# Both directions of the relative shift on one DMA queue: SyncE issues the write of unit n, then the read of unit n-2

**Trace summary.** How to read it: one execution, slowest core, us unless ns; L and a number is a source line. 1 busy time by engine, 2 the same in 40 slices (tenths; PEclk the granted TensorE clock), 3 DMA queues, 4 the chain that set the end, 5 groups by cost and what they waited for, 6 DMA issues and landing times.

```text
span 1453.5 us, 41653 instructions
## 1 busy us (share of the span) xinstructions
PE 1441.7 (99%) x16170; PEld 977.4 (67%) x16170; DVE 1357.5 (93%) x3489; ACT 1226.6 (84%) x1365; POOL 754.8 (52%) x753
## 2 busy tenths in 40 slices
PE   8999999999999999999999999999999999999999
PEld 4566666666676666766666676666766666666666
DVE  6899999999999999999999999999999999999996
ACT  5688888888888898888888888888888888888874
POOL 5575555555655565454655555566554645543410
PEclk9999999999999999999999999999999999999999
DMA  5999999999999999999999999999999999999992
GB/s 197 385 399 394 383 404 386 389 391 379 409 377 399 394 386 397 377 399 383 397 398 373 408 376 397 397 377 407 382 391 392 384 398 380 394 380 389 396 397 108
DMA packets 80867, 550.41 MB, mean 379 GB/s; under 512 B 9376, under 2 KB 10528, under 8 KB 15136
## 3 DMA queue, kind: packets, MB, share of 16 engines
q1 hardware_dynamic: 43376, 278.61, 49.5%
q10 hardware_dynamic: 37296, 269.15, 47.9%
HBM read 274.57 MB, written 273.15 MB: 377 GB/s over the span
## 4 chain that ended last, share of the span: by engine, by line
PE 95%; DMA 2%; ACT 1%; DVE 1%; issue 0%; SPq 0%; ACTq 0%
PE ps_pt L853 35%; PE ps_av L867 19%; PE ps_pos L829 14%; PE ps_job L756 12%; PE ps_job L720 4%; PE ps_job L710 3%; PE ps_job L735 2%; PE ps_con L841 1%; PE ps_job L731 1%; DMA shift<-pos_sb 1%; ACT pt_sb L514 1%; PE ps_job L743 1%; PE ps_job L726 1%; DMA sc_sb<-shift 1%; DMA heads<-in_pe_t 0%
## 5 line engine op out<-in xcount | busy, mean ns | idle before, releaser
L673 DVE CUSTOM_DVE_ANT_0 sc_sb<-ps_con,sc_sb 128x512 f32<-128x512 f32 x1024 | 661.9, 682 | 65.0 <-PE ps_con L841 61.5
L500 ACT COPY pos_sb<-ps_pos 128x1024 f32<-128x1024 f32 x510 | 518.0, 1016 | 180.4 <-PE ps_pos L829 169.4
L681 DVE TENSOR_SCALAR sc_sb<-sc_sb,nmax 128x512 f32<-128x512 f32 x1024 | 629.2, 646 | 0.1
L853 PE MATMUL ps_pt<-c_sb,sc_sb 128*128 128x128 f32 x4048 | 553.5, 280 | 2.5 <-ACT pt_sb L514 1.5
L514 ACT ACTIVATE pt_sb<-ps_pt 128x1024 f32<-128x1024 f32 x506 | 519.1, 1026 | 20.1 <-PE ps_pt L853 18.8
L853 PEld LDWEIGHTS ps_pt<-c_sb,sc_sb 128*128 128x128 f32 x4048 | 433.9, 141 | 127.1 <-issue 93.2
L867 PE MATMUL ps_av<-pt_sb,v_sb 128*9 128x128 f32 x8192 | 319.9, 274 | 0.1
L867 PEld LDWEIGHTS ps_av<-pt_sb,v_sb 128*9 128x9 f32 x8192 | 172.8, 90 | 184.4 <-issue 182.2
L841 PE MATMUL ps_con<-k_stack,q_stack 26*128 26x512 f32 x1024 | 267.5, 496 | 1.8 <-DVE nmax L673 1.5
L396 POOL CAST h<-act_sb 128x512 fp32r<-128x512 f32 x128 | 78.1, 610 | 360.7 <-ACT act_sb L473 357.4
L829 PE MATMUL ps_pos<-p_stack,q_stack 26*128 26x512 f32 x1024 | 259.6, 496 | 1.2 <-ACT pos_sb L500 0.9
(11 more groups left out here) (116 smaller groups left out, 1015.8 us busy)
## 6 DMA issues: line engine op xcount, KB each, us to landing
shift<-pos_sb SPq DMA_DIRECT2D x256, 1026.0 KB, 9.3
sc_sb<-shift ACTq DMA_DIRECT2D x256, 1024.0 KB, 9.8
x_sb<-in_x SPq DMA_DIRECT2D x16, 256.0 KB, 11.8
out<-x_sb SPq DMA_DIRECT2D x15, 256.0 KB, 10.5
c_sb<-in_consts ACTq DMA_DIRECT2D x1, 288.0 KB, 6.8
sc_sb<-in_wp SPq DMA_DIRECT2D x1, 256.0 KB, 5.8
sc_sb<-in_stack_w ACTq DMA_DIRECT2D x1, 256.0 KB, 5.5
heads<-in_pe_t SPq DMA_DIRECT2D x1, 256.0 KB, 6.9
```

Source lines behind the costliest of these rows:

```text
L500: act.copy(to, ps_pos[:, :, :]).then_inc(s_pe, 1)
L673: dve.tensor_tensor_reduce(sc_sb[:, m % N_SC, t, :], ps_con[:, k, :], sc_sb[:, m % N_SC, t, :], -SCALE, 3.4e38, ALU.add, ALU.min, nmax[:, ...
L681: dve.tensor_scalar(sc_sb[:, m % N_SC, t, :], sc_sb[:, m % N_SC, t, :], nmax[:, m % N_SC, t:t + 1], None, ALU.subtract).then_inc(s_sub, 1)
L853: last = pe.transpose(pt_banks(k)[:, j % 2, t * P:(t + 1) * P], sc_sb[:, u % N_SC, t, j * P:(j + 1) * P], id_sb)
```

**Starting point.**

| | us |
|---|---|
| median of 3 runs (lowest to highest) | 1458.08 (1455.66 to 1462.42) |
| the profiled execution: span | 1453.5 |
| PE busy | 1441.7 (99%) |
| DVE busy | 1357.5 (93%) |
| ACT busy | 1226.6 (84%) |
| POOL busy | 754.8 (52%) |
| DMA, packets of SyncE's and ScalarE's queue (q1 and q10), share of 16 engines' span | 49.5% and 47.9% |
| DMA, mean rate | 379 GB/s |

**Task.**

```python
def _relative_shift(pos_score):
    B, Hh, S1, S2 = pos_score.shape
    padded = jnp.concatenate([jnp.zeros((B, Hh, S1, 1), pos_score.dtype), pos_score], axis=-1)
    padded = padded.reshape(B, Hh, S2 + 1, S1)
    return padded[:, :, 1:].reshape(B, Hh, S1, S2)

xn = _layernorm(x)
x = x + attention(xn) + mlp(xn)        # mlp: three +-1 matrices with relu between them

# in attention(x), which normalizes again and forms q, k, v and p = pe @ Wp:
content = jnp.einsum('bihd,bjhd->bhij', q + u_bias, k)
pos = _relative_shift(jnp.einsum('bihd,jhd->bhij', q + v_bias, p))
attn = jax.nn.softmax((content + pos) * scale, axis=-1)
head = jnp.einsum('bhij,bjhd->bihd', attn, v).reshape(B, S, Dm)
return head @ Wo + bo
```

**Patch.** SyncE issues the reads as well. In its step n it issues the write of unit n-1 and behind it the read of unit n-3, which is two units older than that write, with the waits that ScalarE had ahead of the read. ScalarE's loop issues no reads any more; the helper `half_of` goes with them.

```diff
-    SHIFT_H = 8
+    READ_LAG = 2
...
@@ block.sync, for n in STEPS, after the write of unit(n, 1)
                     sp.dma_start(chunks(shift[u % N_SHIFT]),
                                  pos_sb[:, u % N_POS].rearrange("p t c -> p (t c)")) \
                       .then_inc(s_out_w[u % N_POS], 16)
+                v = unit(n, 1 + READ_LAG)
+                if v is not None:
+                    sp.wait_ge(s_out_w[v % N_POS], 16 * (v // N_POS + 1))
+                    wait(sp, s_pt, 2 * (v - N_SC + 1))
+                    if v == N_SC - 1:
+                        sp.wait_ge(s_whl, 1)
+                        sp.wait_ge(s_job, max(job(n, 0, GROUPS - 1) for n in ("PG", "QG")))
+                    sp.dma_start(sc_sb[:, v % N_SC].rearrange("p t c -> p (t c)"),
+                                 chunks(shift[v % N_SHIFT, S:S + S * S])) \
+                      .then_inc(s_in[v % N_SC], 16)
...
@@ block.scalar, for h in HALVES
-                u, i = half_of(h, SHIFT_H)
-                if i == 0:
-                    act.wait_ge(s_out_w[u % N_POS], 16 * (u // N_POS + 1))
-                    wait(act, s_pt, 2 * (u - N_SC + 1))
-                    if u == N_SC - 1:
-                        act.wait_ge(s_whl, 1)
-                        act.wait_ge(s_job, max(job(n, 0, GROUPS - 1) for n in ("PG", "QG")))
-                    act.dma_start(sc_sb[:, u % N_SC].rearrange("p t c -> p (t c)"),
-                                  chunks(shift[u % N_SHIFT, S:S + S * S])) \
-                       .then_inc(s_in[u % N_SC], 16)
```

More of the change, by code:

```diff
@@ L235, in unit @@
             return n - lag if 0 <= n - lag < UNITS else None
-        def half_of(h, lag):
-            k = h - lag
-            return divmod(k, 2) if 0 <= k < 2 * UNITS else (None, None)
         def blocks(h, lag):
```

**Predicted.** TensorE was taken to set the pace, with the DMA limit close by; one queue's 5.55 us a unit, 0.08 to 0.09 above the pace, added about 22 us over 256 units to 1458: 1480 us, range 1453 to 1525.

**Outcome.** Run time stayed within half a per cent, down by 0.27%.

| | before | after |
|---|---|---|
| median, us (20 runs each) | 1457.83 | 1453.63 |
| span of the profiled execution, us | 1453.5 | 1451.2 |
| PE busy, us | 1441.7 | 1439.9 |
| mean DMA rate, GB/s | 379 | 379 |

The ratio of after to before is 0.9973, 95% interval 0.9961 to 0.9985: a gain of 0.3%, small but outside the noise, and nothing of the 22 us that were forecast as a loss. One run of the changed kernel took 1542.60 us in a slower state of the chip and is left out of the ratio. The quickest runs of the two kernels are equal, 1453.01 and 1452.98 us; the others reach 1464.87 us before and 1455.71 after.

What follows compares the result with a forecast made beforehand.

Steps and rivals of the forecast that it cites:

- the 22 us that were forecast as a loss: Whole run: 256 units, each 0.08 to 0.09 us above the pace, add about 22 us to 1458.
- TensorE sets the pace, and the change can act only through the DMA: Stretch 700 to 756: matmuls fill all 56.00 us, and read issues taken from ScalarE (0.52 us each, 256) buy nothing.
- One queue would need 5.55 us a unit, more than the pace of 5.47: The one queue after the change: 2.50 + 2.97 + 0.08 = 5.55 us a unit, 0.08 to 0.09 above the pace.
- The reads' 353 GB/s: Reads on a queue nearly alone on the engines: 353 GB/s at a share of 0.94, 2.97 us a unit.
- The writes' 420: Writes on a queue nearly alone on the engines: 420 GB/s, 2.50 us a unit.
- The loss at each change of direction: Between writes and reads on the one queue: some loss may come on top of 5.55 us; no size given.
- The other side that the forecast named: A steadily fed queue reads at 376 GB/s, a unit needs 5.37 us, time stays 1458 us; chance of same 0.42.
- The DMA engines are as full as TensorE, by a share of 1.01: Stretch 700 to 756: DMA share 1.01 at 396 GB/s, so both limits lie close together.
- Order and issue times hardly move: Shift's DMAs: a read already leaves 0.5 us after a write; a write lands 9.3 us after issue, about two units before its read.

**Why the prediction was wrong.**

**TensorE sets the pace, and the change can act only through the DMA: right.** Before and after, 95 and 96% of the chain that ended last is TensorE, and matmuls fill 1337.70 and 1338.53 us of the same 1340. Taking 256 read issues off ScalarE gave it nothing to do sooner: it idles 169.4 us for TensorE before its copies in the one and 172.3 in the other.

**One queue would need 5.55 us a unit, more than the pace of 5.47: wrong, and this is the step that failed.** The forecast took a rate for each direction from the edges of the run (writes 420 GB/s from the first one, 2.50 us; reads 353 from the last ones, 2.97 us) and laid the two end to end. With the shift's DMAs alone on the chip, one queue alternating writes and reads moved 414 to 417 GB/s, 5.05 us for the 2.10 MB of a unit. With 0.03 MB of x and out at the same rate, a unit takes about 5.13 us.

- The reads' 353 GB/s is the term that was mis-sized. It came from a tail where little work was left: reads alone, steadily fed, moved 422, which is 2.49 us a unit instead of 2.97.
- The writes' 420 came from one single write, and that it served was luck: writes alone, four in flight, moved 335, but in the mix they weren't slow. In the trace of that run a write's packet (8208 bytes on one DMA engine) took 395 ns in the mean with writes alone and 318 ns on the alternating queue, where a read's packet took 317.
- Laying the two end to end was sound with the right rates: 1.051/0.420 + 1.049/0.422 = 4.99 us against 5.05 measured. The loss at each change of direction that the forecast allowed for on top is thus small, 0.06 us a unit by these rates.

**The main cause of what was measured** is thus that one queue can carry more than TensorE's pace asks for: alone on the chip 414 GB/s or more, against 391 GB/s in the kernel. So the change leaves the bound alone. The changed kernel's waits say the same: VectorE waited 1.8 us in all for reads, ScalarE never for a write's landing, and SyncE 1018.1 us for ScalarE's copies before it could write. What the queue could carry at most beside the computation was not measured. The other side that the forecast named (the tail lacked work, TensorE goes on setting the pace, 1458 us) came true in kind; its 376 GB/s for the reads was still too low.

The Trainium skill, "DMA: Bandwidth & Descriptors", section "Issuing engines are not separate DMA queues", says that DMAs started by different engines interleave on the same 16 DMA engines, and that starting them on several engines saves only the time of issue. This case agrees in the main, 391 GB/s on one queue against 390 on two in the kernel. With nothing else on the chip two queues did move 2 to 3% more (424 to 427 against 414 to 417 GB/s), with more reads in flight.

**The DMA engines are as full as TensorE, by a share of 1.01: a misreading.** The share was 1.01 in every steady stretch that was looked at, at 335, 363, 391, 417 and 427 GB/s. It says that packets were always under way, not that no more could be moved. The typical (median) packet of 8 KB took 309 to 314 ns in all of these stretches; where less was moved, more packets took far longer, and a long packet counts as busy all its time. The nearness of the two limits was real but, by the queue's rate alone on the chip, about 6% (391 to 416), not nil.

**Order and issue times hardly move: right for the reads, too short for the writes.** Reads landed after 9.9 us instead of 9.8. Writes, now ahead of the reads in the same queue, landed after 7.9 us instead of 9.3. The forecast put a write's landing about two units ahead of its read; it is the write's issue that lies so far ahead (11.5 us), while the landing left 2.2 us to spare before and 3.6 after (medians). This order is what makes one queue work: with the read ahead of the write on the same queue the kernel took 1586.91 us, 7.9% above the kernel before, because each write then stood behind a wait for the landing of the write two units back.

**The 4 us gained are not settled.** Where the two kernels took 1457.83 and 1453.63 us, their quickest runs are equal (1453.01 and 1452.98), and what the change took away is the spread above them; where the kernel before took 1469.46 us, its quickest run was 1461.61. Two kinds of loss in the trace before are missing after. ScalarE stood at the wait ahead of a read when a write landed late, which cost some 1.06 us in one place, where a write took 13.56 us; 20 reads had waited so before, or nearly, and 3 after. And a subtraction on VectorE took 1.35 us instead of 0.47 in 4 of 15 batches, 0.56 us of time each, against none after. The second is a close race with a GpSimd instruction that starts within 0.1 us of it: the changed kernel lost it twice when run again, so it can't be put down to the change. The Trainium skill, "SBUF — State Buffer", section "Who interferes with whom", says that VectorE in some modes and GpSimd contend for a shared port pair, which the one that issues first holds for its whole instruction while the other is blocked. The durations agree: where VectorE's took 1.35 us it outlasted GpSimd's 1.04, and where it took 0.47, GpSimd's took 1.27 to 1.34. The starts do not show the order: VectorE's came first in both, 31 to 36 ns ahead of GpSimd's in the slow cases and 34 ns or more in the quick ones. That the port is the cause is thus not shown here.

Taking the wait off ScalarE while keeping two queues (ScalarE issued the writes, SyncE the reads) gave 1457.66 us, the kernel before's time within 0.2%, and 0.22% above the changed kernel's in the same series. So the wait alone doesn't explain the gain, unless ScalarE's issues, which stood at another place there, cost as much. In that kernel VectorE was held instead, 5.8 us in eight places by late reads, one of which landed 14.48 us after its issue. Putting the wait back into ScalarE's stream with one queue gave 1455.7 us, 1.05% below the kernel before in the same series. The changed kernel run again lay 0.3% below the kernel before by its median, but its interval takes in no gain. Of the runs, those that gained have one queue with the write ahead of the read. Whether it is the early landing of the writes that counts, and by what path, was not isolated. The kernel before itself moved between the three series, 1457.83, 1459.09 and 1469.46 us; beside it the kernels with one queue and the write ahead took 1453.63, 1454.42 and, with the wait on ScalarE, 1455.7 us.

**What to carry to other kernels.**

A rate read at the tail of a run is not the rate of a fed queue (353 against 422 GB/s here), and a rate of one direction alone need not hold in a mix (335 for writes, which went as fast as the reads beside them); so measure the mix that the kernel will run. A busy share of the DMA engines near 1 doesn't say how far the ceiling is. When two dependent directions share one in-order queue, put what is ready (the write of n) ahead of what waits (the read of n-2): here the other order cost 8%. A wait for a landing stops everything behind it in its engine's stream, whichever engine that is: on ScalarE it cost some 1 us in one place, on SyncE, with the next write behind it, the 8%.

**What was unexpected of the hardware.**

Writes of 1026 KB to the scratch alone, four in flight, moved 335 GB/s, reads of the same memory 422, and both directions mixed 414 to 427: the mix was faster than the mean of the two, and writes alone were slow by a part of their packets (median 314 ns, mean 395); why stays open. One VectorE instruction of the same shape took 0.47 or 1.35 us, with starts against one on GpSimd that differed by a few nanoseconds, and at this place each slow one cost the whole kernel some 0.56 us.
